# First-layer expert weights issued from ScalarE's queue at the start of the inverse stage

### What does this kernel compute?

```python
x = x + _L0_conv_ref(_ln_c(x), L0_conv_W)          # negative L1 distances to 3x3 filters
t = t + _L0_ffn_ref(_ln_t(t), ...)                 # spectral filters: DFT, matrices, inverse DFT
...
x = x + _L1_conv_ref(_ln_c(x), L1_conv_weights, L1_conv_bias)
...
probs = softmax(einsum('bsd,ed->bse', x, gate_w) + gate_b, axis=1)   # over the tokens
topv, topi = top_k(probs, 8)                       # 8 tokens for each of 64 experts
pooled = einsum('bked,bke->bed', gathered, topv)
h = gelu(einsum('ebd,edh->ebh', [pooled, 1], weight1), approximate=False)   # (64, 129, 512)
out = einsum('ebh,eho->ebo', [h, 1], weight2)                               # (64, 513, 128)
outputs = outputs.at[..., flat_idx].add(out * topv)
```

### What was edited?

ScalarE (ACT) waits for the stores of the last chunk but one and then issues the six loads of `w1a` on its own DMA queue, at the head of its part of the inverse stage. SyncE no longer issues them. Nothing else is changed.

```diff
@@ inverse_and_conv, @block.sync
             for dst, name in zip(gate, ("gate_w", "gate_b")):
                 sp.dma_start(dst, dram[name]).then_inc(gate_in, 16)
-            load_experts(sp, dram, w1a, w1_in, range(W1_PARTS[0] // W1_STEP))
             sp.wait_ge(inv_ok, 2 * B)
             load_experts(sp, dram, w1b, w1_in, range(W1_PARTS[0] // W1_STEP, W1_LOADS), W1_PARTS[0] // W1_STEP)
@@ inverse_and_conv, @block.scalar
         def _(act):
+            act.wait_ge(late_out, 16 * QUAD * len(banks_of(last - 1)))
+            load_experts(act, dram, w1a, w1_in, range(W1_PARTS[0] // W1_STEP))
             norm.act_squares(act)
             norm.act_roots(act)
```

### What did one profiled run look like?

The page is one execution under the profiler, slowest core; times in us unless marked ns, Lnnn a source line. Parts: engine busy times, 40 slices in busy tenths (PEclk is TensorE's granted clock), DMA queues, the critical chain, the costliest instruction groups (busy, mean ns, idle before and its releaser), DMA issues. The chain is left out here.

```text
span 1154.7 us, 28566 instructions; the slowest of 8 cores (1147.5 to 1154.7 us)
## 1 busy us (share of the span) xinstructions
PE 1091.4 (95%) x12897; PEld 586.7 (51%) x12897; DVE 906.3 (78%) x1117; ACT 875.9 (76%) x832; POOL 17.5 (2%) x121
## 2 busy tenths in 40 slices
PE   6998999999999999999999999959999999989896
PEld 4544656554554543545543555435555555545542
DVE  5999999899999999999999999843766666603221
ACT  5998999999999999999999999922656555500210
POOL 1000000000000000000000000000000000200010
PEclk8998999999999999999999999989999999989998
DMA  6000003000003000001100000079211111259995
GB/s 170 2 23 23 2 1 102 2 1 2 2 2 92 12 1 2 2 2 45 58 2 2 2 1 4 27 203 249 103 30 32 33 32 33 67 134 329 343 321 212
DMA packets 27139, 78.04 MB, mean 68 GB/s; under 512 B 4094, under 2 KB 13248, under 8 KB 24920
## 3 DMA queue, kind: packets, MB, share of 16 engines
q1 hardware_dynamic: 24922, 72.21, 20.9%
q10 hardware_dynamic: 1648, 3.20, 1.0%
q0 software_dynamic: 448, 0.80, 0.3%
HBM read 66.75 MB, written 9.44 MB: 66 GB/s over the span
## 5 line engine op out<-in xcount | busy, mean ns | idle before, releaser
L631 PE MATMUL a_acc<-a_diff,a_selectors 128*32 128x378 f32 (+3 forms) x8704 | 700.8, 481 | 22.6 <-ACT a_diff L408 17.6
L408 ACT ACTIVATE a_diff<-a_z,a_neg 128x1512 f32<-128x1512 f32 (+2 forms) x488 | 707.1, 1551 | 11.4 <-PE a_acc L631 7.1
L631 PEld LDWEIGHTS a_acc<-a_diff,a_selectors 128*32 128x32 f32 x8704 | 363.6, 110 | 357.7 <-issue 220.1
L543 DVE TENSOR_SCALAR a_diff<-a_z,a_w 128x1458 f32<-128x1458 f32 (+2 forms) x536 | 496.7, 991 | 16.5 <-PE a_acc L631 15.5
L948 PEld LDWEIGHTS bm_gp<-h_hats,k_mat 128*128 128x128 bf16 x2048 | 92.6, 97 | 77.1 <-ACT h_gf L1041 37.5
L555 DVE SCALAR_TENSOR_TENSOR a_diff<-a_z,a_w,a_diff 128x1512 f32<-128x1512 f32 x64 | 114.7, 1792 | 1.0
L948 PE MATMUL bm_gp<-h_hats,k_mat 128*128 128x96 bf16 (+1 forms) x2048 | 112.2, 206 | 1.6 <-PEq L649 1.5
L1041 ACT ACTIVATE bm_gf<-bm_gp 128x384 f32<-128x384 f32 (+1 forms) x128 | 58.1, 496 | 47.1 <-PE bm_gp L948 46.9
L1009 DVE COPY h_gf<-bm_gp 128x384 f32<-128x384 f32 (+1 forms) x128 | 66.4, 561 | 32.8 <-PE bm_gp L948 32.7
L1009 DVE COPY bm_gf<-bm_gp 128x384 f32<-128x384 f32 (+1 forms) x128 | 66.7, 561 | 29.3 <-PE bm_gp L948 29.1
L1041 ACT ACTIVATE h_gf<-bm_gp 128x384 f32<-128x384 f32 (+1 forms) x128 | 56.7, 495 | 37.3 <-PE bm_gp L948 37.3
(11 more groups left out here) (225 smaller groups left out, 435.1 us busy)
## 6 DMA issues: line engine op xcount, KB each, us to landing
k_w1a<-in_w SPq DMA_DIRECT2D x10, 2048.0 KB, 21.1
a_cand<-in_mat SPq DMA_DIRECT2D x4, 2048.0 KB, 14.4
k_mat<-in_w SPq DMA_DIRECT2D x4, 2048.0 KB, 46.0
k_mat<-scratch_mat_parts SPq DMA_DIRECT2D x12, 512.0 KB, 29.8
scratch_mat_parts<-a_mpart SPq DMA_DIRECT2D x4, 768.0 KB, 5.3
scratch_utab<-h_gf SPq DMA_DIRECT2D x5, 576.0 KB, 9.3
bm_uc<-scratch_utab SPq DMA_DIRECT2D x5, 576.0 KB, 4.3
k_mat<-in_idft SPq DMA_DIRECT2D x2, 1274.0 KB
```

The source lines that it names most:

```text
L408: act.activation(placed(n, g, t), image(t), ACT.Relu, bias=neg[:, t.j, t.tap, g:g + 1]).then_inc(act_tile, 1)
L543: dve.tensor_scalar(placed(n, g, t), image(t), scalar, None, ALU.max).then_inc(dve_tile, 1)
L631: mm = pe.matmul(to, selectors[:, t.j * PER_GROUP:(t.j + 1) * PER_GROUP], at, start=(n == 0), stop=(n == STEPS - 1), skip_group_check=True)
```

### How long did it take before?

| what | before |
|---|---|
| median time, lowest, highest of 3 runs | 1155.8 us, 1154.72 us, 1209.3 us |
| profiled execution: time, span of its slowest core | 1156.45 us, 1154.7 us |
| TensorE busy over the span | 95% |
| DMA share and GB/s, 1015 to 1020 us | 0.83, 178 |
| the same, 1025 to 1030 us | 0.75, 152 |
| the same, 1030 to 1035 us | 0.01, 2 |
| the same, 1060 to 1080 us | 0.99, 343 |
| the same, 1100 to 1120 us | 0.95, 309 |
| granted clock, 1020 to 1025, 1025 to 1030, 1030 to 1035 us | 0.70, 0.61, 1.00 |
| a load of rows, 96 KB, on SPq, from issue to landing (median) | 7.0 us |
| the last load of 1024 KB before the experts, issued at 1088.61 us, from issue to landing | 21.2 us |

### What happened to the run time?

The edit cost 2.6% of the run time.

The kernel became slower: the ratio to the kernel before is 1.0256 (95% interval 1.0233 to 1.028). The profiled execution took 1185.98 us, with a span of 1184.2 us on its slowest core, against 1156.45 and 1154.7 us. The median over all four executions, 1246.76 us, is not used here: two of them were disturbed, with one die at a lower granted clock, and the ratio leaves them out.

A forecast was written before the change was run, and what follows sets the result against it. The prediction took the end to hang on the last weights' landing, their issue waiting for the experts' start, set by TensorE's chain. It summed 1155.8 + 8 - 2.5 to about 1161 us, range 1152 to 1173 us.

The forecast's parts named there:

- What sets the end: Last stage: the end hangs on the last weights landing at 1143.8 us, not issuable before the experts begin at 1106.6 us.
- with half the rate from 1020 us on, they end some 7.5 us later: Inverse stage: table loads and the stores behind them, busy until 1030 us, end some 7.5 us later beside w1a.
- The last rows then take some 4 us more: Inverse stage: the last rows, loaded at 1033.1 us with some 7 us to landing, take some 4 us more.
- the second half of the inverse table: Inverse stage: needed at about 1033 us, it is hit too, but its stall lies within the same 8 us.
- The slack of 3 us that TensorE had for the last rows: Inverse stage: TensorE needs the rows for its last eight products at about 1044 us, leaving 3 us.
- The delay of 8 us of the experts' start: After the inverse: the experts, and all behind them, start about 8 us later.
- The 2.5 us to come off in the last stage: Last stage: the last 10.5 MB take 30.6 us at 343 GB/s plus some 2 us, against 35.2 us: 2.5 us off.
- The strongest other side, small transfers that hardly wait, 1153 us: Inverse stage: the 3 us slack holds small transfers, only the 2.5 us remain, 1153 us; no separate chance given.

### Why was the prediction wrong?

**Main cause.** The late rows (those of the last two chunks of the spectral stage), 512 B a piece, share the DMA engines with 12.6 MB of weights in pieces of 16 KB, and the engines give each queue the same number of packets: 360 and 360 in 15 us, which were 0.17 MB of rows and 5.11 MB of weights. So the last rows come through only when the weights are nearly through. Their stores landed in 38.3 us instead of 6.3 us (medians), TensorE stood still in the inverse for 24.7 us in two stops, and took 5.6 us more for the same 64 products; the eight behind the first stop ran at a granted clock of 0.50. That is the whole loss of 29.5 us but for small terms. With the weights in ScalarE's queue but behind the rows, the kernel took 0.9998 of the time before: the meeting is the cause, and the queue isn't. With the weights early in pieces of 8 and 2 KB the same stores landed in 22.0 and 10.4 us.

Point by point:

- **What sets the end** (the landing of the last weights, which can't be issued before the experts start, and the experts hang on TensorE's chain): right. The chain still ends with that landing, and the DMA engines idle ahead of its issue as forecast (share 0.22 from 1120 to 1140 us).
- **The failed step: "with half the rate from 1020 us on, they end some 7.5 us later".** "They" are the loads of the inverse table and the stores of the last rows. The prediction split the engines between the queues by bytes. They were split by packets, and the queue with 512 B pieces got 0.17 MB beside 5.11 MB of 16 KB pieces. From the first store to the load behind them, 47.0 us passed instead of 12.6 us, 34 us more and not 7.5 us.
- **"The last rows then take some 4 us more"**: the load of these rows came when the weights were through, and took 4.6 us from issue to its products. Where a run let it meet the weights by itself, with the weights held until the stores had landed, it took 25.3 us, and the kernel came to 1.0149 of the time before.
- **The rows of the last chunk but one**: the prediction priced only the last rows. The load of the rows before them landed 26.6 us after its issue instead of 10.0 us (medians), and TensorE stood still for 9.10 us of the 24.7 us until it came. For the second half of the inverse table, whose stall the prediction allowed for, TensorE never stopped.
- **The slack of 3 us that TensorE had for the last rows**: it was taken from 7.0 us for a load of rows, a median over eight such loads. In the kernel before the last ones landed in 4.0 us, so the slack was nearer 6 us, far too little for a delay of 34 us in any case.
- **The delay of 8 us of the experts' start**: 27.9 us. Of it 5.6 us is a term that the prediction hadn't: after an idle time of 9.10 us eight products took 5.60 us at a granted clock of 0.50. In the run with the weights in 8 KB pieces the same eight took 2.90 us after a stop of 0.96 us, at a granted clock of 1.00. A granted clock of 0.50 is the lower of TensorE's two levels, 1.2 instead of 2.4 GHz.
- **The 2.5 us to come off in the last stage**, because the engines would be free when the last 10.5 MB of weights are issued: nothing came off. From the start of the experts to the end it took 49.7 us against 48.1 us. The last weights took 36.1 us from issue to the product that needs them, against 35.2 us, with the engines idle ahead of them. The estimate took 343 GB/s and 2 us to start; the windows show 320 GB/s from 1138.5 to 1162.5 us, little moves after 1170.5 us, and the product starts at 1172.5 us. The rate was sized too high and the time to land too short; why the rate was lower than in the full stretch of the kernel before, no run shows.
- **The strongest other side, small transfers that hardly wait, 1153 us**: it named the right question, how two queues share, and the answer lay beyond the forecast on the slow side. The chance of 0.05 for slower by over 2% and the upper bound of 1173 us were both too low: the split by bytes was an assumption, priced as if it were a measurement. The trace of the kernel before could have tested it. From 764 to 772 us both queues had work there, and moved 93 packets with 1.74 MB and 96 packets with 0.32 MB: equal numbers, not equal bytes.

The Trainium skill, page "DMA: Bandwidth & Descriptors", section "Issuing engines are not separate DMA queues", says that transfers from all issuing engines end up on the same 16 DMA engines and interleave, and that a second issuer saves only issue time. The runs agree: without the meeting, the other queue gave 0.9998.

### What carries over to other kernels?

Before a bulk load (many MB in large pieces) is moved to an idle queue, look for small transfers on a chain that will be in flight at the same time, and count pieces, not bytes: here a queue of small pieces got one piece for each large one, 512 B for 16 KB. A stretch of the old trace in which both queues have work shows how they share. Here the bulk load belonged behind the last small transfer that the chain needed: there it cost nothing. And ask first whether the load's early landing can move the end at all: here the last third of the weights had to wait for the experts' start in any case, so there was little to win, and nothing was won.

### What did the runs show that was not expected?

- Cutting the bulk load into small pieces protected the small transfers, but made the bulk load the loser against the next one (0.83 MB beside 6.16 MB, in 428 and 419 packets), and its issuer was held: with `w1a`, the weights that the change moves, in 2 KB pieces ScalarE was 72.4 us in issuing 24 loads (3.14 us for six loads of 16 KB pieces), and TensorE waited 35.3 us for its squares. The kernel took 1.0363 of the time before, more than with the change itself.
- With the early weights in 8 KB pieces the stores of the last rows landed 16 us sooner (22.0 against 38.3 us), yet the kernel gained almost nothing (1.0233 against 1.0256): its chain of a store and a load that must follow it met the bulk load twice, and the last rows came 49.9 us after the first store, against 51.7 us.
